# A third row buffer for the additions of the first experts, and gathers issued ahead of them

**Profile.** The page is one execution under the profiler, slowest core; times in us unless marked ns, Lnnn a source line. Parts: engine busy times, 40 slices in busy tenths (PEclk is TensorE's granted clock), DMA queues, the critical chain, the costliest instruction groups (busy, mean ns, idle before and its releaser), DMA issues. The chain is left out here.

```text
span 2197.3 us, 34584 instructions
## 1 busy us (share of the span) xinstructions
PE 1743.9 (79%) x9155; PEld 1385.2 (63%) x9156; DVE 1522.4 (69%) x2887; ACT 959.1 (44%) x1867; POOL 1110.5 (51%) x806
## 2 busy tenths in 40 slices
PE   4899889247999999999999798687841159999990
PEld 4566565126888888888888455464521158888880
DVE  5466776664777787777887323978879657777774
ACT  4355362221444444434444323535333147777773
POOL 1000624553677777777687200025447647777761
PEclk9898999666999999999999898888875579999995
DMA  6011011024777787888887511021010269999867
GB/s 262 1 39 58 20 58 39 1 78 150 202 201 191 197 233 201 209 211 216 205 244 163 189 44 38 23 74 58 1 58 1 91 205 260 258 254 255 255 156 251
DMA packets 134248, 310.14 MB, mean 141 GB/s; under 512 B 30632, under 2 KB 31240, under 8 KB 132520
## 3 DMA queue, kind: packets, MB, share of 16 engines
q1 hardware_dynamic: 68728, 196.24, 25.7%
q0 software_dynamic: 63168, 108.89, 24.6%
q10 hardware_dynamic: 2288, 4.29, 0.5%
HBM read 234.48 MB, written 93.16 MB: 149 GB/s over the span
## 5 line engine op out<-in xcount | busy, mean ns | idle before, releaser
L98 POOL DMA_INDIRECT tab_rows<-pair,slot x256 | 312.6, 1221 | 487.0 <-DVEq L751 314.6
L1253 POOL DMA_INDIRECT xg<-x_rows,ids x167 | 211.3, 1265 | 65.6 <-issue 42.6
L90 PE MATMUL gu<-wgu_h,xgT_h 128*128 x648 | 234.5, 362 | 6.9 <-DVE xgT_l L1429 4.1
L90 PE MATMUL gu<-wgu_l,xgT_h 128*128 x648 | 220.2, 340 | 0.0
L90 PE MATMUL gu<-wgu_h,xgT_l 128*128 x648 | 219.1, 338 | 0.0
L1262 POOL DMA_INDIRECT odd_rows<-ysb,ids x80 | 149.0, 1862 | 76.0 <-DMA odd_rows<-ysb,ids 41.5
L1262 POOL DMA_INDIRECT acc_rows<-ysb,ids x80 | 141.6, 1769 | 67.6 <-DMA acc_rows<-ysb,ids 33.1
L1309 ACT ACTIVATE ysb<-yp,wts 128x512 f32<-128x512 f32 x160 | 110.2, 688 | 144.0 <-PE yp L1536 112.3
L90 PE MATMUL guk<-xgT_hk,wgu_hk 128*128 128x192 f32 x576 | 161.2, 280 | 0.0
L1429 DVE TENSOR_TENSOR xgT_l<-tpx,xgT_h 128x512 fp32r<-128x512 f32 x163 | 112.3, 689 | 68.5 <-ACT xgT_h L1295 62.9
L1299 ACT ACTIVATE sg<-gu 128x192 f32<-128x192 f32 x162 | 53.6, 331 | 240.2 <-PE gu L90 214.8
(11 more groups left out here) (498 smaller groups left out, 5067.8 us busy)
## 6 DMA issues: line engine op xcount, KB each, us to landing
wgu_sb<-in_wgu SPq DMA_DIRECT2D x64, 768.0 KB
wgu_sbk<-in_wgu SPq DMA_DIRECT2D x48, 768.0 KB
wd_sb<-in_wd SPq DMA_DIRECT2D x64, 256.0 KB
wd_sbk<-in_wd SPq DMA_DIRECT2D x48, 256.0 KB
ct<-in_ctxT SPq DMA_DIRECT2D x8, 1024.0 KB
wd_sb<-in_wd SPq DMA_DIRECT2D x64, 128.0 KB
wd_sbk<-in_wd SPq DMA_DIRECT2D x48, 128.0 KB
odd_rows<-zero SPq DMA_DIRECT2D x1, 4352.0 KB, 15.3
```

Of the source, the lines that this page charges most:

```text
L90: i = nc.tensor.matmul(out, left(k), right(k), start=(start and k == 0 and m == 0), stop=(k == ops - 1 and m == 2))
L98: nc.gpsimd.indirect_dma_start(out=tab, out_offset=bass.IndirectOffsetOnAxis(ap=s["slot"][:, n:n + 1].bitcast(U32), axis=0), in_=s["pair"] ...
L1253: nc.gpsimd.indirect_dma_start(out=xg[:, t % G, :], out_offset=None, in_=x, in_offset=bass.IndirectOffsetOnAxis(ap=ids[:, t:t + 1].bitcast ...
```

**Timings so far.**

| what | value |
|---|---|
| time, median of 3 runs | 2174.53 us |
| lowest to highest | 2170.31 to 2190.89 us |
| span of the profiled execution | 2197.3 us |
| tile transposes of the first experts, first to last | 544.4 to 1208.3 us |
| their stretch from 880 to 1000 us: TensorE busy | 113.52 of 120 us |
| the same stretch: GpSimd busy | 85.62 of 120 us |
| the same stretch: granted TensorE clock, DMA share | 1.00, 0.83 |
| gathers and additions (software queue) from 546 to 1214 us | 47.6% of the 16 DMA engines |
| weight loads (hardware queue) in the same stretch | 32.8% |

**Reference program.**

```python
def _L0_ffn_ref(hidden_states, gate_w, gate_proj_w, up_proj_w, down_proj_w):   # 64 experts, 8 for each token
    x = hidden_states.reshape(-1, h)
    routing_weights, selected = jax.lax.top_k(x @ gate_w, K)
    routing_weights = jax.nn.softmax(routing_weights, axis=-1)
    ...
    gate = jax.lax.ragged_dot(hidden_sorted, gate_proj_w, group_sizes)
    up = jax.lax.ragged_dot(hidden_sorted, up_proj_w, group_sizes)
    down = jax.lax.ragged_dot(jax.nn.silu(gate) * up, down_proj_w, group_sizes)
    out = jnp.sum(down[unsort].reshape(-1, K, h) * routing_weights[..., None], axis=1)
...
x = _layernorm(x + _L0_ffn_ref(x, ...), axis=-1)
x = _layernorm(x + _L1_attn_ref(x, ...), axis=-1)
```

**Patch.** There is a third DRAM tensor, `third0`, cleared at the start beside `odd0`. Tile t of the first experts adds into tensor t % 3 and waits for the addition of tile t - 3; completions are counted on four semaphores, by t % 4, which ScalarE waits on too before it writes `ysb` again. On GpSimd the gather of tile t + 7 now stands ahead of the addition of tile t. The clearing of `xg` is waited for in another way. The second mixer joins the third tensor too: for the first batch by one more load (1 MB) and four more additions on VectorE, for each of the other three by one more DMA that adds 1 MB, after the one that was there.

```diff
-            clear_rows(sp, d["odd0"], zero, s_zero)
+            for n in ("odd0", "third0"):
+                clear_rows(sp, d[n], zero, s_zero)
...
-    tab, x, acc = d[f"tab{which}"], d[f"x{('2', '5')[which]}"], (d[f"acc{which}"], d[f"odd{which}"])
+    tab, x, acc = d[f"tab{which}"], d[f"x{('2', '5')[which]}"], [d[f"{n}{which}"] for n in ("acc", "odd", "third")]
...
             def scatter_add(t):
-                if t >= 2:
-                    pool.wait_ge(s_add[t % 2], (t // 2) * 16)
+                if t >= 3:
+                    pool.wait_ge(s_add[(t - 3) % G], ((t - 3) // G) * 16 + 16)
                 pool.wait_ge(s_ye, t + 3)
                 nc.gpsimd.indirect_dma_start(
-                    out=acc[t % 2], out_offset=bass.IndirectOffsetOnAxis(ap=ids[:, t:t + 1].bitcast(U32), axis=0),
+                    out=acc[t % 3], out_offset=bass.IndirectOffsetOnAxis(ap=ids[:, t:t + 1].bitcast(U32), axis=0),
                     in_=ysb[:, t % G, :], in_offset=None, bounds_check=TOK + 15, oob_is_err=False,
-                    compute_op=ALU.add).then_inc(s_add[t % 2], 16)
-
-            pool.wait_ge(s_iota, 1)
+                    compute_op=ALU.add).then_inc(s_add[t % G], 16)
+
...
                     for t in range(g * G, (g + 1) * G):
-                        scatter_add(t)
                         pool.wait_ge(s_xT, t + LEAD - G + 1)
                         gather(t + LEAD)
+                        scatter_add(t)
...
                 if not peeled:
-                    act.wait_ge(s_add[q % 2], g * (8 * G) + (q // 2) * 16 - 16)
+                    act.wait_ge(s_add[q], g * 16)
...
-            nc.vector.memset(xg[:, :, :], 0.0).then_inc(s_iota, 1)
+            c.done(nc.vector.memset(xg[:, :, :], 0.0))
...
             load_x(0)
-            sp.dma_start(x4[:, :, :], d["odd0"][0:S, :].rearrange("(j p) n -> p j n", p=P)).then_inc(s_in, 16)
+            for dst, n in ((x4, "odd0"), (res, "third0")):
+                sp.dma_start(dst[:, :, :], d[n][0:S, :].rearrange("(j p) n -> p j n", p=P)).then_inc(s_in, 16)
...
-                pool.wait_ge(s_in, n * 16 + (B + 2) * 16)
+                pool.wait_ge(s_in, n * 16 + (B + 3) * 16)
                 nc.gpsimd.dma_start(x3[:, :, :], d["odd0"][bass.ds(n * S, S), :].rearrange("(j p) n -> p j n", p=P),
+                                    accum_op=ALU.add).then_inc(s_odd, 16)
+                pool.wait_ge(s_odd, n * 32 - 16)
+                nc.gpsimd.dma_start(x3[:, :, :], d["third0"][bass.ds(n * S, S), :].rearrange("(j p) n -> p j n", p=P),
                                     accum_op=ALU.add).then_inc(s_odd, 16)
...
                 if peeled:
-                    dve.wait_ge(s_in, (B + 2) * 16)
-                    for j in range(BT):
-                        nc.vector.tensor_tensor(x3[:, j, :], x3[:, j, :], x4[:, j, :], ALU.add).then_inc(s_joined, 1)
-                    dve.wait_ge(s_joined, BT)
+                    dve.wait_ge(s_in, (B + 3) * 16)
+                    for m, more in enumerate((x4, res)):
+                        for j in range(BT):
+                            nc.vector.tensor_tensor(x3[:, j, :], x3[:, j, :], more[:, j, :], ALU.add).then_inc(s_joined, 1)
+                        dve.wait_ge(s_joined, BT * (m + 1))
                 else:
-                    dve.wait_ge(s_odd, n * 16)
+                    dve.wait_ge(s_odd, n * 32)
```

More of the change, by code:

```diff
@@ L371, in _ @@
             batches(sp, step)
-            sp.wait_ge(s_zero, 64)
+            sp.wait_ge(s_zero, 80)
         @block.gpsimd
@@ L403, in step @@
                     settle(pool, passed)
-                    pool.wait_ge(s_zero, 64)
+                    pool.wait_ge(s_zero, 80)
                     scatter(nc, d["tab0"], s, E0 * REG0 - 1, s_scat)
@@ L1164, in experts @@
         passed = s["passed"]
-        s_iota = sem("tile_numbers")
         c_dve = sem("dve_step")
@@ L1276, in _ @@
                     for t in range(g * G, (g + 1) * G):
-                        scatter_add(t)
                         pool.wait_ge(s_xT, t + LEAD - G + 1)
                         gather(t + LEAD)
+                        scatter_add(t)
                     settle(pool, passed)
-            for n in range(2):
-                pool.wait_ge(s_add[n], n_steps * (8 * G))
+            for q in range(G):
+                pool.wait_ge(s_add[q], n_steps * 16)
             for q in range(G):
@@ L2041, in _ @@
             batches(sp, step)
-            sp.wait_ge(s_zero, 128)
+            sp.wait_ge(s_zero, 144)
         @block.gpsimd
@@ L2071, in _ @@
                 settle(pool, passed)
-                pool.wait_ge(s_zero, 128)
+                pool.wait_ge(s_zero, 144)
                 scatter(nc, d["tab1"], s, E1 * REG1 - 1, s_scat)
@@ L2220, in step @@
                 if b is None:
-                    act.wait_ge(s_zero, 128)
+                    act.wait_ge(s_zero, 144)
                 averaged(a)
@@ L2777, in finish @@
         NI, NW = (m + n for m, n in zip(LOADS0, (4, 6)))
-        loaded = [(s["mixer"][0], 2 * B * 16 + 16), (s["mixer"][1], 2 * B * 16), (s["weights"][0], NI * 16), (s["weights"][1], NW * 16),
-                  (s["mixer"][7], 128), (s["router"][0], 2 * ROUTED), (s["router"][1], 2 * ROUTED), (s["router"][4], 2 * ROUTED)]
+        loaded = [(s["mixer"][0], 2 * B * 16 + 32), (s["mixer"][1], 2 * B * 16), (s["weights"][0], NI * 16), (s["weights"][1], NW * 16),
+                  (s["mixer"][7], 144), (s["router"][0], 2 * ROUTED), (s["router"][1], 2 * ROUTED), (s["router"][4], 2 * ROUTED)]
         passed = s["passed"]
@@ L2845, in program @@
                  gathered=[[sem(f"rows_gathered{n}_{q}") for q in range(G)] for n in range(2)],
-                 added=[[sem(f"even_tiles_added{n}"), sem(f"odd_tiles_added{n}")] for n in range(2)],
+                 added=[[sem(f"tiles_added0_{q}") for q in range(G)], [sem("even_tiles_added1"), sem("odd_tiles_added1")]],
                  split=sem("xT_split"), weights=[sem("first_weights_loaded"), sem("weights_loaded")], asked=[sem(f"root_asked{n}") for n in range(3)],
@@ L2911, in build @@
     for n, rows, cols, dt in (("x2", TOK + P, D, F32), ("x5", TOK + P, D, F32), ("acc0", TOK + P, D, F32), ("acc1", TOK + P, D, F32),
-                              ("odd0", TOK + P, D, F32), ("odd1", TOK + P, D, F32),
+                              ("odd0", TOK + P, D, F32), ("third0", TOK + P, D, F32), ("odd1", TOK + P, D, F32),
                               ("tab0", E0 * REG0 + P, 2, I32), ("tab1", E1 * REG1 + P, 2, I32)):
```

**Forecast.** TensorE was taken to set the pace. From 2174.5 us, first experts -30, first batch's join +7, second batch +2 and later batches +2 sum to -19 us: 2155 us, range 2130 to 2182 us.

**After the run.** The kernel now needs 0.74% less time.

The change makes the kernel a little faster: ratio 0.9926 to the kernel before, 95% interval 0.9903 to 0.9949, medians 2163.93 us (14 runs, 2155.68 to 2177.27) and 2182.61 us (14 runs, 2170.31 to 2190.89). Taken off the 2182.6 us before, the ratio is worth 16 us, between 11 and 21 us. The medians themselves are 18.7 us apart, inside that range.

What follows compares the result with a forecast made beforehand.

Steps and rivals of the forecast that it cites:

- The first experts, forecast at -30 us: First experts: about 25 of the 29.9 us of late transposes come back, perhaps 5 more from a steadier TensorE: -30 us.
- added 5 us: First experts: perhaps 5 us more gained from a steadier TensorE, beside about 25 of the 29.9 us.
- The order of gather and addition: GpSimd, first experts: with the gather first, its data starts earlier by at least the addition's 1.9 us, here 3.9 us.
- the 2 us that were missing: First experts, one case: the transposes at 950.44 come 2.01 us late, about 7.4 us after their gather.
- The three terms of the 3.9 us: GpSimd, one case: addition's wait 1.71 us, its hold on GpSimd 1.89 us, and 0.3 us until the gather.
- +7 us for the first batch: Second mixer's start: VectorE adds another 2.50 us after a load landing maybe 4 to 5 us later, all on the path.
- +4 us for the others: Second mixer: two DMA additions in sequence just about fit; +2 us for the second batch, +2 us for later ones together.
- No cost of the clearing: Start of the kernel: clearing the third tensor lies in the quiet start and costs nothing.
- The way to the other side: Slower if additions in flight delay gathers, the 29.9 us stay and each later batch's join costs 5 us: about 2197 us.

**Why the prediction was right, and which of its reasons was not.**

- **Main cause.** The gain comes from letting an addition wait for the third last one instead of the second last. With that wait alone put back to the second last, all else as changed, the ratio to the kernel before went from 0.9926 [0.9903, 0.9949] to 1.0056 [1.0021, 1.0092], and GpSimd waited 97.8 us for additions again instead of none. TensorE at its best takes 3.91 us a tile, so two tiles' additions are due every 7.8 us. In the kernel with that wait put back, the semaphore records show 158 of the 160 additions in full: they landed 3.6 to 9.8 us after their start, median 6.3 us, 34 of them after more than 7.8 us. Two additions' starts also came as little as 6.5 us apart. A late landing held GpSimd, and with it the gathers behind the waiting addition, so that TensorE's transposes came late 39 times there and 32 times in the kernel before. A wait for the third last leaves 11.7 us, more than any of those landings, and more than any after the change (3.5 to 9.7 us, median 5.7 us, 155 additions).
- **The size.** Forecast were 2155 us and 0.9% less; measured were 2163.9 us and 0.74% less (0.51 to 0.97%). The kernel before had a median of 2174.5 us when the forecast was made and 2182.6 us over 14 runs, so the forecast of 19 us compares with 16 us. That it came so near is in part luck: the first experts gave about 10 us less than forecast, joining the third tensor cost 4 to 6 us less, and the two errors partly cancel.
- **The first experts, forecast at -30 us, gave -20.3 us.** This was the term that was mis-sized. It took TensorE's 29.9 us of idle weight loads before late transposes as time lost, and added 5 us. But weight loads run ahead of products: the products themselves had idled only 16.7 us for the same cause, and idle gaps of 0.47 us occur before transposes also where no rows are late. The time lost lay between the two figures. A count of tile intervals prices it without either: 4.24 us before, 4.12 us after, over 162 intervals 20.3 us. Two profiles of the same first experts differ by 4.9 us, so the profiles support 15 to 20 us; the times, 16 us with the join's 5 us added, say about 21 us.
- **The order of gather and addition was credited with the earlier gathers, and that step was wrong.** The prediction reckoned that the gather, once first, starts 3.9 us earlier, more than the 2 us that were missing. With the order changed alone, the kernel took 0.9996 [0.9963, 1.0028] of the time before and its transposes were late 30 times, 32.1 us in all. The gather then stands behind the addition of the tile before, which waits just as long. The three terms of the 3.9 us were the addition's wait, its issue and a gap, and the reordered program has an addition with the same three in front of each gather. With the third tensor and the old order the ratio was 0.9928 [0.9899, 0.9958], the whole gain; the new order removes another 12 late tiles (8.4 us of idle weight loads), about 3 us of the stage, below what times or single profiles resolve.
- **The join of the third tensor at the start of the second mixer, forecast at +7 us for the first batch and +4 us for the others.** The first batch cost 4.6 to 5.0 us: from the stage's first load to the first batch's statistics it is 16.0 to 16.1 us in the four kernels with the join, 11.1 and 11.4 us in the two without. The second addition took the 2.5 us reckoned, but VectorE waited 10.83 us for the loads instead of 8.64 us, 2.2 us more and not 4 to 5. The later batches show no cost: from the second batch's statistics to the end it is 902.6 to 903.8 us with the join, and 897.0 and 903.9 us without. The second batch's two joining DMAs fit, as the second started 16.3 us ahead of those statistics. The +7.4 us between the two profiles holds 2.7 us more, which can't be told from scatter. With the join alone, never adding into the third tensor, the kernel took 1.0024 [1.0001, 1.0047] of the time before.
- **No cost of the clearing shows, as forecast.** Three profiles with it reach the first tile's transposes at 502.5 to 504.0 us, and one without it, the kernel with the order alone changed, at 503.0 us.
- **The way to the other side didn't come true.** More additions in flight did not starve the gathers: after the change no transposes waited for them, at a DMA share of 0.89 against 0.83.

Two places of the Trainium skill bear on this. "DMA: Bandwidth & Descriptors", in its section "Two DMAs through the same engine are not ordered", says that such transfers aren't ordered and that only a completed semaphore says that data has landed; that is why additions with common rows must wait at all, and no run here takes the wait away. The same page, in its section "Anatomy of one DMA — SWDGE (gpsimd) path", fits a fixed 2.0 us plus the bytes over 436 GB/s, and puts most of the fixed part down to the receipt from memory. By it an estimate for an addition's 256 KB is 2.6 us; the traces of these two kernels have 3.5 to 9.8 us, beside weight loads and gathers, and the measurement decides: at the page's figure no addition would have been waited for at 7.8 us for two tiles.

**What to carry to other kernels.**

Where an engine issues two kinds of work in order, and one kind waits for its own earlier landings, compare the slowest of those landing times, and not their median, with the pace times the number of buffers: here up to 9.8 us (median 6.3 us) against 2 x 3.91 us. In this kernel, where some landings were longer than that, another buffer paid and changing the order of the two kinds didn't. Price a stall by the intervals of the bottleneck's own work, not by the idle time of a unit that runs ahead of it.

**What the runs showed of the hardware that was not expected.**

- An indirect DMA that adds 128 rows of 2 KB into DRAM landed 3.5 to 9.8 us after its start in two kernels, median 5.7 us after the change and 6.3 us with the old wait put back. GpSimd was held 1.6 to 3.2 us for issuing it.
- The same program's first mixer, with nothing changed in it, reached the first experts at 521.3 us in one profile and 503.0 us in another. The granted clock doesn't tell the two apart: from 150 to 200 us it was 0.78 and 0.79 (0.86 in the profile that got there at 496.1 us). The late profile alone has four waits of 7 to 12 us in that mixer: VectorE 11.6 us at 263 us and 8.7 us at 359 us, ScalarE 7.8 us at 437 us and VectorE 7.4 us at 446 us, all for something that the profile doesn't name. Their cause, and how much of the 18 us they make, stay open. A single pair of spans would have credited the change with 38.6 us.
